# Order of the key and query projections, the first pair's load, and an attention written out in place of a loop

### What does this kernel compute?

```python
xn = _layernorm(x, axis=-1)
q = (xn @ Wq + bq).reshape(B, S, H, HD)          # S = 4096, H = 16, HD = 16
k = (xn @ Wk + bk).reshape(B, S, H, HD)
v = (xn @ Wv + bv).reshape(B, S, H, HD)
scores = einsum('bthd,bshd->bhts', q, k) / sqrt(HD) + alibi[None]
scores = where(causal, -inf, scores)
out = einsum('bhts,bshd->bthd', softmax(scores, axis=-1), v).reshape(B, S, D) @ Wo + bo
g = silu(_L1_ffn_ref(xn, ...))                   # product-key lookup of experts
x = x + out * g
```

### What was edited?

The projections go by half of the output columns first and by key or query second, so that after 16 of 32 steps the keys and queries of pairs 0 to 3 are stored. At that point SyncE waits for those four stores and issues the sixteen loads of pair 0 (three parts, keys and queries, both heads, and the constant rows), and goes on with the stores of the second half. The attention loads pairs 1 to 7 only. The loops of all engines are replaced by instructions written out for all eight pairs, and what belongs to a ninth pair is left out: its loads, its copies of the values, its maxima and scores, its seven exponentials. The seven last slots only finish pair 7.

```diff
+LOADS = 16
...
+def load_pair(sp, d, m, p, u):
+
+    heads = d["kq16"].rearrange("w s (h e) n -> w s h e n", e=HD)
+    ka, qa = m.ka[u], m.qa[u]
+    for hd in range(2):
+        r0 = hd * ROWS
+        h = bass.ds(2 * p + hd, 1)
+        for which, dst, order in ((0, ka, (0, 1, 0)), (1, qa, (0, 0, 1))):
+            for half, r in zip(order, (0, HD, LO)):
+                sp.dma_start(dst[r0 + r:r0 + r + HD, :], heads[which, half, h, :, :]
+                             ).then_inc(m.pair_loaded[u].sem, 16)
+        sp.dma_start(ka[r0 + SPEC:r0 + LO, :], d["kspec"][h, :, :]).then_inc(m.pair_loaded[u].sem, 16)
+        sp.dma_start(qa[r0 + SPEC:r0 + LO, :], d["qspec"]).then_inc(m.pair_loaded[u].sem, 16)
...
-    steps = [(w, c, q) for w in range(2) for c in range(CC) for q in range(NQ)]
+    steps = [(w, c, q) for c in range(CC) for w in range(2) for q in range(NQ)]
...
                 sp.dma_start(d["kq16"][w, :, c * P:(c + 1) * P, q * QB:(q + BATCH) * QB].rearrange("s r n -> r s n"),
                              halves[b][:, :, :]).then_inc(kept[b], 16)
+                if n + BATCH == len(steps) // 2:
+                    for b in range(2):
+                        sp.wait_ge(kept[b], 16 * len(steps) // BATCH // 4)
+                    load_pair(sp, d, m, 0, 0)
...
-    LOADS = 16
-    c_load = [Count(mem, f"pair{u}_loaded", 16 * LOADS) for u in range(2)]
+    c_load = m.pair_loaded
...
-            def load(p, u, source):
+            for p in range(1, PAIRS):
                 sp.wait_ge(c_pv.sem, c_pv.at(p, -GROUPS))
-                ka, qa = m.ka[u], m.qa[u]
-                for hd in range(2):
-                    r0 = hd * ROWS
-                    h = bass.ds(2 * source + hd, 1)
-                    for which, dst, order in ((0, ka, (0, 1, 0)), (1, qa, (0, 0, 1))):
-                        for half, r in zip(order, (0, HD, LO)):
-                            sp.dma_start(dst[r0 + r:r0 + r + HD, :], heads[which, half, h, :, :]
-                                         ).then_inc(c_load[u].sem, 16)
-                    sp.dma_start(ka[r0 + SPEC:r0 + LO, :], d["kspec"][h, :, :]).then_inc(c_load[u].sem, 16)
-                    sp.dma_start(qa[r0 + SPEC:r0 + LO, :], d["qspec"]).then_inc(c_load[u].sem, 16)
-
-            heads = d["kq16"].rearrange("w s (h e) n -> w s h e n", e=HD)
-            with sp.Fori(0, PAIRS // 2) as i:
-                for u in range(2):
-                    load(2 * i + u, u, 2 * i + u)
-            load(PAIRS, 0, 0)
-            sp.wait_ge(c_load[0].sem, c_load[0].at(PAIRS // 2, 16 * LOADS))
+                load_pair(sp, d, m, p, p % 2)
 
         @block.gpsimd
         def _(pool):
-            def prepare(p, u, source):
+            def prepare(p, u):
                 pool.wait_ge(c_pv.sem, c_pv.at(p, -GROUPS))
                 pool.sem_inc(gates, 1)
                 nc.gpsimd.tensor_copy(m.vpair[u][:, :, :, 0:HD + 1],
-                                      m.vall[:, :, bass.ds(2 * source, 2), :]).then_inc(c_vp.sem, 1)
-                nc.gpsimd.tensor_copy(abias[u][:, :, :], m.abias[:, bass.ds(2 * source, 2), :]).then_inc(c_vp.sem, 1)
-
-            with pool.Fori(0, PAIRS // 2) as i:
-                for u in range(2):
-                    prepare(2 * i + u, u, 2 * i + u)
-            prepare(PAIRS, 0, 0)
+                                      m.vall[:, :, bass.ds(2 * p, 2), :]).then_inc(c_vp.sem, 1)
+                nc.gpsimd.tensor_copy(abias[u][:, :, :], m.abias[:, bass.ds(2 * p, 2), :]).then_inc(c_vp.sem, 1)
+
+            for p in range(PAIRS):
+                prepare(p, p % 2)
...
-                exponential(p, u, s)
+                if p < PAIRS:
+                    exponential(p, u, s)
                 turn = turn_at(s)
-                if turn:
+                if turn and p + turn[1] < PAIRS:
                     b, nxt = turn
                     take_rows(p + nxt, u ^ nxt, b)
                 done = block_before(s, COPY)
-                if done and (began or not done[1]):
+                if done and (began if done[1] else p < PAIRS):
                     copy_block(p - 1 if done[1] else p, done[0])
...
-            with act.Fori(0, PAIRS // 2) as i:
-                for u in range(2):
-                    for s in range(LEAD, LEAD + SLOTS):
-                        slot(2 * i + u, u, s)
+            for p in range(PAIRS):
+                for s in range(LEAD, LEAD + SLOTS):
+                    slot(p, p % 2, s)
...
-                    vec.wait_ge(c_sq.sem, c_sq.at(pp, n + 1))
-                    nc.vector.tensor_reduce(mxc[b % 2][:, hd, a, k:k + 1], sq[:, n % 2, 0:w], AXX,
-                                            ALU.max).then_inc(c_max.sem, 1)
+                    if pp < PAIRS:
+                        vec.wait_ge(c_sq.sem, c_sq.at(pp, n + 1))
+                        nc.vector.tensor_reduce(mxc[b % 2][:, hd, a, k:k + 1], sq[:, n % 2, 0:w], AXX,
+                                                ALU.max).then_inc(c_max.sem, 1)
                     since = n - chunks_end[b - 1] if b else n
-                    if since < 4 and (b or x >= CHUNKS):
+                    if since < 4 and (pp < PAIRS if b else x >= CHUNKS):
...
-            with vec.Fori(0, PAIRS // 2) as i:
-                ch.enter(i, 2 * (4 * NQ + 1))
-                for u in range(2):
-                    for s in range(LEAD, LEAD + SLOTS):
-                        slot(2 * i + u, s)
-                ch.leave(PAIRS // 2)
+            for p in range(PAIRS):
+                for s in range(LEAD, LEAD + SLOTS):
+                    slot(p, s)
...
-            def maxima_scores(i, u, lo, hi):
+            def maxima_scores(first, lo, hi):
 
                 for x in range(lo, hi):
-                    p, uu, n = where(2 * i + u, u, x, CHUNKS)
+                    p, uu, n = where(first, first % 2, x, CHUNKS)
+                    if p == PAIRS:
+                        continue
                     b, hd, a, k = chunks[n]
                     w = (a + 1) * P if k == b else QB
                     if n == 0:
-                        pe.wait_ge(c_load[uu].sem, c_load[uu].at(i, 16 * LOADS * (2 if uu < u else 1)))
+                        pe.wait_ge(c_load[uu].sem, c_load[uu].at(p // 2, 16 * LOADS))
...
-            def slot(i, u, s, began=True):
-                p, uu, n = where(2 * i + u, u, s, SLOTS)
+            def slot(first, s, began=True):
+                p, uu, n = where(first, first % 2, s, SLOTS)
+                live = p < PAIRS
                 x = AHEAD + 2 * s
-                scores(p, uu, n, 0)
-                maxima_scores(i, u, x, x + 1)
+                if live:
+                    scores(p, uu, n, 0)
+                maxima_scores(first, x, x + 1)
                 s0 = n - 3 - (n % 2 == 0)
-                if s0 >= 0:
+                if s0 >= 0 and live:
                     weighted(p, uu, s0, int(n % 2 == 0))
-                elif began:
+                elif s0 < 0 and began:
                     weighted(p - 1, 1 - uu, s0 + SLOTS, int(n % 2 == 0))
-                scores(p, uu, n, 1)
+                if live:
+                    scores(p, uu, n, 1)
                 turned_now = turn_at(n)
-                if turned_now:
+                if turned_now and p + turned_now[1] < PAIRS:
                     pe.wait_ge(c_att.sem, c_att.at(p, picks_before(n)))
                     turn(p + turned_now[1], turned_now[0])
-                maxima_scores(i, u, x + 1, x + 2)
+                maxima_scores(first, x + 1, x + 2)
                 for part in range(2):
                     done = block_before(n, PICK + part)
-                    if done and (began or not done[1]):
-                        pick(p - 1 if done[1] else p, done[0], c_rows.at(p, turns_until(n)), part)
+                    if done and (began if done[1] else live):
+                        rows = min(c_rows.at(p, turns_until(n)), c_rows.at(PAIRS, 0))
+                        pick(p - 1 if done[1] else p, done[0], rows, part)
 
             pe.sem_inc(c_pv.sem, c_pv.credit)
             pe.sem_inc(c_pick.sem, c_pick.credit)
             rest_from = 0
             for b in early:
-                maxima_scores(0, 0, rest_from, chunks_end[b] + 8)
+                maxima_scores(0, rest_from, chunks_end[b] + 8)
                 turn(0, b)
                 rest_from = chunks_end[b] + 8
-            maxima_scores(0, 0, rest_from, AHEAD)
+            maxima_scores(0, rest_from, AHEAD)
             for s in range(LEAD):
-                slot(0, 0, s, began=False)
-            with pe.Fori(0, PAIRS // 2) as i:
-                for u in range(2):
-                    for s in range(LEAD, LEAD + SLOTS):
-                        slot(i, u, s)
+                slot(0, s, began=False)
+            for p in range(PAIRS):
+                for s in range(LEAD, LEAD + SLOTS):
+                    slot(p, s)
```

(1 more changed line is left out.)

### What does the profiler show before the change?

The page is one execution under the profiler, slowest core; times in us unless marked ns, Lnnn a source line. Parts: engine busy times, 40 slices in busy tenths (PEclk is TensorE's granted clock), DMA queues, the critical chain, the costliest instruction groups (busy, mean ns, idle before and its releaser), DMA issues. The chain is left out here.

```text
span 4297.2 us, 100170 instructions
## 1 busy us (share of the span) xinstructions
PE 3735.4 (87%) x36411; PEld 2453.6 (57%) x36411; DVE 3355.6 (78%) x10999; ACT 2056.9 (48%) x2322; POOL 102.7 (2%) x142
## 2 busy tenths in 40 slices
PE   5899627999989999999899994888888888888888
PEld 3688524333333333333333353777777887777778
DVE  4122354888878887888788867999999999999995
ACT  2011122477777776777677742333333333333332
POOL 0200210000000000000000000000000000000000
PEclk8799868799999999999999997899888999998989
DMA  2478634101010101010101030000000000000000
GB/s 107 188 291 297 213 136 110 42 2 18 2 19 2 18 2 19 2 18 2 19 2 18 2 109 26 7 16 15 12 12 12 12 12 12 12 12 12 13 15 11
DMA packets 95395, 198.49 MB, mean 46 GB/s; under 512 B 16192, under 2 KB 75880, under 8 KB 81768
## 3 DMA queue, kind: packets, MB, share of 16 engines
q1 hardware_dynamic: 84448, 168.40, 12.7%
q0 software_dynamic: 4608, 12.59, 0.9%
q10 hardware_dynamic: 6048, 13.63, 0.9%
HBM read 154.74 MB, written 39.85 MB: 45 GB/s over the span
## 5 line engine op out<-in xcount | busy, mean ns | idle before, releaser
L1083 DVE TENSOR_REDUCE mxc<-sq 128x1 f32<-128x512 f32 (+2 forms) x2402 | 1457.3, 641 | 314.5 <-PE sq L1139 169.8
L1006 ACT ACTIVATE pT<-st,abias_pair 128x1024 f32<-128x1024 f32 (+1 forms) x1159 | 1228.5, 1067 | 396.5 <-PE st L1157 249.8
L1139 PE MATMUL sq<-ka,qa 54*128 54x512 f16 (+2 forms) x2402 | 862.5, 377 | 47.4 <-DMA qa<-in_qspec 25.2
L1157 PE MATMUL st<-qa,ka 54*128 54x512 f16 (+1 forms) x2318 | 797.3, 375 | 55.3 <-issue 24.1
L1184 PE MATMUL o<-pT,vpair 128*32 128x256 f32 x8728 | 703.5, 394 | 2.2
L1157 PEld LDWEIGHTS st<-qa,ka 54*128 54x128 f16 x2318 | 203.3, 93 | 625.5 <-issue 479.9
L1615 PE MATMUL ps_up<-arena,G 128*128 128x256 f32 x2048 | 474.1, 394 | 25.1 <-DVE G L1792 25.1
L1574 PE MATMUL ps_down<-xh_t,arena 128*128 128x128 f32 x4096 | 472.8, 276 | 5.4 <-ACT G L1641 5.4
L1574 PEld LDWEIGHTS ps_down<-xh_t,arena 128*128 128x128 f32 x4096 | 466.8, 193 | 12.8 <-ACT G L1641 11.1
L1615 PEld LDWEIGHTS ps_up<-arena,G 128*128 128x128 f32 x2048 | 403.4, 198 | 86.4 <-DVE G L1792 28.5
L1666 ACT ACT_TABLE_LOAD x32 | 41.1, 1283 | 637.0 <-PE ps_up L1615 637.0
(11 more groups left out here) (251 smaller groups left out, 4384.8 us busy)
## 6 DMA issues: line engine op xcount, KB each, us to landing
w<-in_w SPq DMA_DIRECT2D x80, 1024.0 KB
kq<-halves SPq DMA_DIRECT2D x8, 1024.0 KB, 3.9
ka<-kq SPq DMA_DIRECT2D x54, 128.0 KB
qa<-kq SPq DMA_DIRECT2D x54, 128.0 KB
sorted_x<-blank SPq DMA_DIRECT2D x5, 1024.0 KB, 9.0
xs<-sorted_x SPq DMA_DIRECT2D x40, 128.0 KB
sorted_y<-y ACTq DMA_DIRECT2D x40, 128.0 KB, 1.7
x_rows<-in_x SPq DMA_DIRECT2D x4, 1024.0 KB, 9.5
```

The source lines that it names most:

```text
L1006: nc.scalar.activation(pT[s % 4][:, :, q0:], st[:, s % 2, :, q0:], ACT.Exp, bias=abias[u][:, hd, kt:kt + 1]).then_inc(c_exp.sem, 1)
L1083: nc.vector.tensor_reduce(mxc[b % 2][:, hd, a, k:k + 1], sq[:, n % 2, 0:w], AXX, ALU.max).then_inc(c_max.sem, 1)
L1139: last = mm(sq[:, n % 2, 0:w], m.qa[uu][used, q:q + P], m.ka[uu][used, k * QB:k * QB + w], start=True, stop=(k < b))
L1157: last = mm(st[:, s % 2, j, q0:], m.ka[u][used, kt * P:(kt + 1) * P], m.qa[u][used, b * QB + q0:(b + 1) * QB], start=True, stop=(r < 0))
```

### How fast was the old version?

| what | value |
|---|---|
| median of 3 runs | 4303.65 us |
| profiled execution: its time, its span | 4298.87 us, 4297.2 us |
| PE / DVE / ACT busy, share of the span | 87% / 78% / 48% |
| row maxima, DVE TENSOR_REDUCE mxc<-sq | 2402 times, 1457.3 us |
| exponentials, ACT pT<-st | 1159 times, 1228.5 us |
| scores for maxima, PE sq<-ka,qa | 2402 times, 862.5 us |
| scores, PE st<-qa,ka | 2318 times, 797.3 us |

### What happened to the run time?

Run time went down by 1.6%.

The changed kernel took 4235.98 us (median of 4 runs, 4228.55 to 4247.95) beside 4303.68 us (the three runs of the kernel before and a fourth), a ratio of 0.9841 with a 95% interval of 0.9815 to 0.9868. That is 67.7 us less; 62 were forecast. Measured again later on another chip, beside 4304.77 us, it took 4225.87 us: 0.9817, interval 0.9793 to 0.9840. Its executions spread over 26 us and fall into two sorts: five took 4221 to 4234 us with a mean granted clock of 0.917 or 0.918, three took 4238 to 4248 us with 0.910 to 0.913.

What follows compares the result with a forecast made beforehand. TensorE was taken to set the steady attention's pace, busy 194.5 of 200 us. The terms summed as 10 + 4 + 36 + 12 = 62 us less, the rest unchanged, giving 4242 us, range 4218 to 4268.

Steps and rivals of the forecast that it cites:

- the start: Before the attention: TensorE's 25.2 us idle until pair 0 is loaded shrinks to about 10; less 5 for delayed stores, gain 10.
- a higher clock in the prologue: In the prologue: if TensorE arrives at full clock instead of 1.2 GHz, VectorE wastes less, gaining 4 us.
- the three back edges: At the loop's back edges: three TensorE standstills of 7 to 9 us and the clock drop behind, 12 times 3, 36 us.
- the last 42 slots: In the attention's tail: slots at 1.2 us lose up to two dummy chunks each and fall towards ScalarE's pace, 6 us.
- the run-out: After the last real exponential: attention runs from 2519.8 to 2530.6, while a drain needs about 4.5 us; gain 6.
- The feared outcome: At seven pair boundaries: slow code fetch under loads stalls about 14 us each, 98 for 36, some 4340 us; slower at 0.04.
- The named collision: In the projections: sixteen early loads share a queue with remaining stores, delaying them and VectorE's buffers; 5 us taken back.
- a drain: After the last real exponential: finishing the attention was taken to need about 4.5 us.

### Why was the prediction right, and where it was not?

The forecast was 62 us less: 10 for the start (TensorE idles less before its first score product), 4 for a higher clock in the prologue (from there to the first exponential), 36 for the three back edges of the loop, 6 for the last 42 slots, in which no chunks of a ninth pair run along, and 6 for the run-out behind the last exponential that counts. Measured were 67.7 us less (ratio 0.9841, 0.9815 to 0.9868). Below, the traces of the kernel before and of the changed kernel are compared; the latter was profiled twice, in a slower and in a faster execution (4246.3 and 4224.1 us), and the faster is meant where none is named.

**The main cause is that the loops are gone.** Two kernels, both with the new order, the early load and the ninth pair's work, one looped and one written out, took 4297.97 and 4239.46 us: 58.5 us. In the traces of before and after, 49.2 of the 73.1 us between the two spans lie between the eighth exponential and the 103rd of pair 7. 38.0 of these 49.2 us are the back edges, 12.7 us for each of three; forecast were 36. The prediction had read them rightly, as a standstill with no releaser plus what the low clock behind it costs. That nothing of this would be left once the code is written out was the author's expectation. In the kernel before, the longest gap between exponentials is 2.4 us at the four pair boundaries inside the loop's body and 9.2 to 11.2 us at the three back edges; in the changed kernel it is 2.1 us at each boundary.

**What a back edge costs was taken apart.** With the pairs' loads issued 34 to 44 us later (those at the first back edge at 1271.0 us in place of 1226.8), the looped kernel became 16.5 us faster (0.9958, 0.9946 to 0.9971). TensorE's standstills fell from 9.1, 7.2 and 7.9 us to 3.7, 3.3 and 3.7 us. In the kernel before, the first of a pair's loads, 1.77 MB in all, was issued 8.3 us ahead of each standstill, their last packets began 8.3 to 8.8 us after its start, and the first instruction packet began only 4.1 to 6.0 us into it; with the loads away it began after 0.7 us. From that packet on it took 2.6 to 3.1 us in either kernel until TensorE went on. So 3.3 to 3.7 us of the standstill stay without the loads, and 3.9 to 5.4 us of it, in which the instruction packets come late, are there only with the loads in the queues. TensorE's granted clock fell to 0.50 in all six standstills, for 10.2 to 20.5 us, and the whole edge still cost 9.2 us. That is 10.5 us less for three edges; the rest of the 16.5 us between the medians is not seen in the profiled execution, one of the slower of seven.

Written out, the same bursts of loads meet the code at every pair boundary. At some of them the next large instruction packet comes 17 to 18 us after the one before, against 13 us elsewhere, and still the longest gap between exponentials is 2.3 us (3.1 us in the slower execution). The feared outcome, that straight code is fetched too slowly under a pair's loads, did not come.

**A term was missing: 11.2 us in the steady slots.** A pair without a back edge took 209.5 us in the loop and 208.0 us written out. The difference is spread over the pair, about 0.01 us for a slot: from the 51st exponential to the next pair's first it took 134.4 to 134.6 us in each looped pair and 133.5 us in each written out. The prediction had counted nothing there. With the same work the looped kernel (order and early load alone) fetched 3.18 MB of instructions between 700 and 2560 us and the written-out one (ninth pair put back) 2.54 MB, and their traces hold 99962 and 92394 instructions; whether that is what costs the time was not isolated.

**The start: forecast 10, measured 12.4 in the traces.** With the order and early load alone the kernel took 8.8 us less (0.9980, 0.9970 to 0.9990), and without them the changed kernel took 10.6 us more (12.2 in the stretch up to the first score product). The named collision happened: the sixteen loads delayed the next store, whose landing took 13.2 us against 3.9 for the typical one, and VectorE waited 10.3 us for the buffer (13.4 and 10.5 us in the slower execution). TensorE's idle time ahead of the attention fell from 25.2 to 6.8 us, where about 10 had been forecast, and the last store was delayed by 6.1 us, where 5 had been forecast; 18.4 less 6.1 makes the 12.3 or 12.4.

**The prologue's clock: forecast 4, measured 0.** The step that failed is that a shorter idle time would leave the clock up. The granted clock fell to 0.50 2 us into the idle time of 6.8 us (5 us in the slower execution) and stayed there until 70 us after the first score product (77 us in the slower); before, behind 25.2 us of idle time, it was 71 us. From the first score product to the first exponential it took 61.9 to 62.0 us in all three. TensorE was busy 46.0 of 55 us there (745 to 800 us), and 7.4 of the other 9.0 it waited for VectorE's maxima. Why the clock stayed low through the prologue is open. Whether the prologue would be shorter at full clock was never seen.

**The last slots: forecast 6, measured 6.5 or minus 7.5.** The last 42 slots went from 59.6 to 53.1 us as long as the clock held, and took 67.1 us in an execution in which it fell to 0.50 for 48 us. In the 10 us before it fell TensorE had been busy for 8.59 us with 88 matmuls; in the same 10 us of the execution in which it held, for 8.58 us with 88 matmuls. So nothing that TensorE did just before tells the two apart, and why the clock falls in some executions only stays open. Three of eight executions had the lower mean clock (0.910 to 0.913) and took 4238 to 4248 us, the others 4221 to 4234 us; that the fall in the last slots is what divides them is seen in one profile of each sort. Written out with only TensorE's ninth-pair products put back the 42 slots took 59.2 us, with all of the ninth pair 58.8 us: the gain is TensorE's time and not VectorE's, and 0.8 of the 6.5 us is not the ninth pair's but came with the loops.

**The run-out: forecast 6, measured 7.7.** It fell from 11.5 to 3.8 us in the faster execution, and to 3.7 us in the slower. With the ninth pair put back it was 11.5 us again. The 4.5 us that the forecast took for a drain were the author's estimate; no trace of the kernel before shows it, and 3.7 to 3.8 us were measured. What leaving out the ninth pair is worth for the whole kernel is shown by these stretches alone: the kernel with it put back had a ratio of 0.9844 (0.9828 to 0.9861), the changed kernel 0.9841 and 0.9817 in its two series, with intervals that overlap.

The sum for the faster profiled execution is 12.4 for the start, 0.5 for the first exponentials, 49.2, 6.5 and 7.7; with 4.5 lost ahead of the change and 1.3 gained behind it, 73.1 us. For the slower one it is 50.9 us. The rest of the kernel moved by up to 5 us from one execution to another, which no term here explains. The five forecast terms alone came to 64.6 us in the faster execution, against 62. That the median came as near as 67.7 is in part luck: the 11.2 us that nobody had counted made up for the executions in which the clock fell and for what was lost elsewhere.

### What carries over to other kernels?

Look at the trace for standstills of all engines at once that nothing releases, at equal distances; count what one costs in progress and not in idle time (12.7 us here for a standstill of 7 to 9), and see what the queues carry at that moment. Writing the loop out, or if that is too much code keeping big loads away from the jump, are then two separate steps, worth 58.5 and 16.5 us here by the medians. A transfer that is issued early into a queue with other work can delay that work (here a store landed after 13.2 us in place of 3.9): check what waits for the buffers behind it.

### What did the runs show of the hardware?

At the loop's jump the first instruction packet began 4.1 to 6.0 us into the standstill with 1.77 MB of loads in the queues, and 0.7 us into it once the loads were moved. A standstill of only 3.3 to 3.7 us, behind which TensorE has a full load waiting, still brought 13.7 to 17.1 us at a granted clock of 0.50, so that halving a wait did not halve its price (9.2 us in place of 12.7). And TensorE's clock can differ between executions of the same kernel in the same slots: 48 us at 0.50 in one, none in another, worth 14.0 us in those slots, after 10 us in which TensorE had done the same.
